# Moving two groups of transposes behind key and value matmuls in a cross-attention tile loop

### What does this kernel compute?

```python
def _L0_xattn_ref(query, key, value, spatial_bias, directional_bias, key_padding_mask, attn_mask, Wq, bq, Wk, bk, Wv, bv, Wo, bo):
    q = (query @ Wq.T + bq).reshape(B, T, H, D).transpose(0, 2, 1, 3)
    k = (key @ Wk.T + bk).reshape(B, S, H, D).transpose(0, 2, 1, 3)
    v = (value @ Wv.T + bv).reshape(B, S, H, D).transpose(0, 2, 1, 3)
    scores = jnp.einsum('bhtd,bhsd->bhts', q, k) * scale
    scores = scores + attn_mask[None, None, :, :]
    scores = jnp.where(pad, -jnp.inf, scores)
...
    probs = jax.nn.softmax(scores, axis=-1)
    out = jnp.einsum('bhts,bhsd->bhtd', probs, v)
    out = out.transpose(0, 2, 1, 3).reshape(B, T, E)
    return out @ Wo.T + bo

x = x + _L0_xattn_ref(_layernorm(x, axis=-1), ctx_1024, ctx_1024, ..., mask_BxS2_bf0, fside_SxS2_0, ...)
```

### What was edited?

In TensorE's step of the first stage, group 2 of the transposes moves from before `keys(p, pp, 1)` (six matmuls of 512 columns) to behind it, and group 6 from before the last part of the value projection (six matmuls of 256 columns) to behind it. No instruction is added or removed.

```diff
@@ -718,11 +718,10 @@
                     mm.then_inc(q_done, 1)
                 if live(a):
                     transposes(a, 1)
-                if live(a):
-                    transposes(a, 2)
                 if live(p):
                     keys(p, pp, 1)
                 if live(a):
+                    transposes(a, 2)
                     transposes(a, 3)
                 if live(e):
                     if live(p):
@@ -752,11 +751,10 @@
                     values(p, pp, 1, (0,))
                 if live(a):
                     transposes(a, 5)
-                if live(a):
-                    transposes(a, 6)
                 if live(p):
                     values(p, pp, 1, (1,))
                 if live(a):
+                    transposes(a, 6)
                     transposes(a, 7)
                     if live(p):
                         pe.wait_ge(v_ready, 2 * p + 1)
```

### What did one profiled run look like?

The page is one execution under the profiler, slowest core; times in us unless marked ns, Lnnn a source line. Parts: engine busy times, 40 slices in busy tenths (PEclk is TensorE's granted clock), DMA queues, the critical chain, the costliest instruction groups (busy, mean ns, idle before and its releaser), DMA issues. The chain is left out here.

```text
span 2265.0 us, 58237 instructions
## 1 busy us (share of the span) xinstructions
PE 2064.5 (91%) x19590; PEld 1573.3 (69%) x19591; DVE 1478.8 (65%) x4201; ACT 1150.6 (51%) x2573; POOL 979.3 (43%) x1089
## 2 busy tenths in 40 slices
PE   6999999999899989998999999988978988787776
PEld 5898888889699986565566666657757877633333
DVE  5888888888566664883333333335876777687876
ACT  4777777777444443275222222225444555466664
POOL 4555445555200003343666666643223344226664
PEclk9999999999789898999999999998979999999997
DMA  4111100011000013050222222228630000000001
GB/s 142 34 33 41 31 31 31 31 31 50 2 11 9 9 15 110 0 204 19 82 86 87 87 88 83 89 67 297 243 113 10 8 7 9 6 0 10 19 10 37
DMA packets 120639, 128.81 MB, mean 57 GB/s; under 512 B 77665, under 2 KB 95202, under 8 KB 119266
## 3 DMA queue, kind: packets, MB, share of 16 engines
q1 hardware_dynamic: 105122, 87.12, 12.4%
q0 software_dynamic: 13824, 37.77, 5.2%
q10 hardware_dynamic: 1600, 2.72, 0.3%
HBM read 96.11 MB, written 27.26 MB: 54 GB/s over the span
## 5 line engine op out<-in xcount | busy, mean ns | idle before, releaser
L544 ACT ACTIVATE xa_prob<-xa_neg_s,xa_neg_max 128x256 f32<-128x256 f32 x512 | 228.8, 501 | 140.7 <-DVE xa_neg_max L421 140.5
L1927 PE MATMUL ex_ps_h<-moew_w,ex_xT 128*128 x576 | 273.1, 597 | 1.6 <-DVE ex_xT L1975 1.6
L1975 DVE COPY ex_xT<-ex_ps_x 128x256 f32<-128x256 f32 x144 | 61.1, 424 | 247.3 <-PE ex_ps_x L1934 247.3
L421 DVE CUSTOM_DVE_ANT_0 xa_neg_s<-xa_ps_s,xa_mask 128x256 f32<-128x256 f32 x512 | 193.5, 420 | 34.8 <-PE xa_ps_s L621 32.0
L1906 POOL DMA_INDIRECT ex_xg<-xn_rows,moe_in_row x144 | 139.6, 970 | 105.5 <-PE ex_ps_x L1934 96.5
L1960 ACT ACTIVATE ex_act_g<-ex_ps_h 128x256 f32<-128x256 f32 x144 | 55.2, 383 | 234.7 <-PE ex_ps_h L1927 234.7
L1911 POOL DMA_INDIRECT expert_outs<-moe_y,moe_out_row x144 | 142.1, 987 | 60.9 <-ACT moe_y L1964 59.1
L1941 PE MATMUL ex_ps_y<-moew_xw,ex_gT 128*128 x576 | 148.4, 380 | 1.2 <-DVE ex_gT L1985 1.2
L1927 PEld LDWEIGHTS ex_ps_h<-moew_w,ex_xT 128*128 128x128 f32 x576 | 98.7, 191 | 72.0 <-issue 72.0
L2564 PE MATMUL ff_ps_y<-ffw_h,ffw_tap 128*128 128x512 f32 x256 | 127.3, 620 | 14.8 <-DVE ff_y L2422 14.7
L368 POOL TENSOR_TENSOR xa_qz<-xa_q,xa_in_pair 128x256 fp32r<-128x256 f32 x128 | 74.5, 613 | 140.8 <-DVE xa_q L469 140.8
(11 more groups left out here) (325 smaller groups left out, 5401.6 us busy)
## 6 DMA issues: line engine op xcount, KB each, us to landing
xa_ctxT<-in_ctxT_dram SPq DMA_DIRECT2D x32, 512.0 KB, 3.5
xb_ctx_rows<-in_ctx_rows_dram SPq DMA_DIRECT2D x32, 512.0 KB, 3.7
xb_expert_y<-expert_outs SPq DMA_DIRECT2D x32, 512.0 KB, 4.6
moew_w<-in_moe_w_dram SPq DMA_DIRECT2D x8, 1024.0 KB, 11.8
xn_rows<-rs_xn SPq DMA_DIRECT2D x8, 512.0 KB, 2.9
moew_xw<-in_moe_w_dram SPq DMA_DIRECT2D x8, 512.0 KB, 20.5
out_dram<-g_x SPq DMA_DIRECT2D x7, 512.0 KB, 2.9
g_x<-in_x_dram SPq DMA_DIRECT2D x2, 1536.0 KB, 14.4
```

The costliest lines, as they stand in the source:

```text
L421: ins = nc.vector.tensor_tensor_reduce(neg_s[:, u % 4, g, :], ps_s[j][:, g * S:(g + 1) * S], mask[:, b, :], -1.0, 3e38, ALU.add, ALU.min, ...
L544: ins = nc.scalar.activation(prob[:, u % 4, i, :], neg_s[:, u % 4, i, :], ACT.Exp, bias=neg_max[:, u % 4, i:i + 1], scale=-1.0)
L1927: mm = nc.tensor.matmul(ps_h[1 - par][:, :], xT[:, 1 - par, k, :], c.w1[:, own, k, :], start=(k == 0), stop=(k == KC - 1))
```

### What were the times without the change?

| what | value |
|---|---|
| time, median of 3 runs | 2266.83 us (2258.17 to 2269.28) |
| profiled execution, its own time | 2266.83 us |
| its span in the trace | 2265.0 us |
| TensorE matmul busy | 2064.5 us (91%) |
| TensorE weight load busy | 1573.3 us (69%) |
| VectorE busy | 1478.8 us (65%) |
| ScalarE busy | 1150.6 us (51%) |
| GpSimd busy | 979.3 us (43%) |
| mean granted TensorE clock | 0.954 |

### Faster or slower?

Run time went up by 0.99%.

The changed kernel takes 2288.07 us (median; 2286.78 to 2291.79) against 2266.66 us before: 21.4 us more, a ratio of 1.0099 with a 95% interval of 1.0082 to 1.0117. The prediction was 2273 us, 2265 to 2281. The span of the profiled execution grew from 2265.0 to 2287.8 us, at a mean granted clock of 0.954 and 0.953. All of it arises in the first stage: the polynomial attention's first transposes start at 616.7 us before and at 639.9 us after (23.2 later), and the end is 22.8 later. One of the ten runs of the last kernel under Experiments took 5161.35 us, against 2269.68 to 2271.99 us for the other nine, and is left out of its median.

What follows compares the result with a forecast made beforehand. The prediction took TensorE to bound the first stage, the cross attention, and added 31 x 0.24 = 7 us to 2266.8 us for 2274 us. It predicted 2273 us, 8 times in 10 between 2265 and 2281.

Steps and rivals of the forecast that it cites:

- The same instructions run in another order, and nothing is removed: TensorE, first stage: key and value matmuls moving ahead of a transpose group have no wait to fill; no instruction is removed.
- The copy of group 2: First half of the change: scores wait for ScalarE's copy, starting at 414.6 instead of 414.38; 0.2 to 0.28 us new wait.
- The second half: Group 6 ends near 404.56, ScalarE reaches its copy at about 404.7 anyway: nothing added, the 0.28 us wait stays.
- None of it hidden: First stage: 31 steps hold both parts, 31 x 0.24 = 7 us, all of it paid as TensorE is the bound.
- The rival, 2287 us: Transposes land 0.2 us later than drawn, both halves lose that: 31 x (0.24 + 0.4) = 20 us; slower by over 0.5%: 0.25.

Runs made afterwards that it cites:

- the last kernel under Experiments: Kernel before the change, with the queries projected ahead of group 0's transposes and scaled ahead of normalising the earlier tile's heads: 2270.45 us, ratio 1.0020.

### Why was the prediction wrong?

**The main cause.** Group 2 of the transposes had been filling a wait, the wait was left open when it moved, and its time was then paid elsewhere. The loss is 21.4 us, and 0.73 us in each of 31 tile steps accounts for it. Of this, 0.43 us is group 2 itself. Before, it stood between the query projection and the second key projection, which writes over the queries' PSUM bank and so has to wait until VectorE has read them. The key projection starts 3.96 us after the transposes of xn, the normalised input, in both kernels: taking four transposes out from ahead of it moved nothing forward. What had been free work now runs behind the keys on the engine that bounds the stage. With the queries made and read earlier in the changed kernel, the distance fell to 3.42 us and the time to 2270.0 us, 18.1 us back. The same edit in the kernel before gave 2270.5 us, so with early queries the change costs nothing that can be measured. The other 0.30 us is the wait for ScalarE's copy of group 2, which the next scores overwrite: with group 2 put in the middle of the key projection this wait vanished and the kernel took 2279.1 us, 9.0 us back.

**"The same instructions run in another order, and nothing is removed": this step failed.** The prediction said that the key and value matmuls that move ahead of a transpose group have no wait to fill, and that the order is free of cost except at the score bank. The first is true, but what matters is the reverse: whether the moved transposes had been filling a wait. Its sum kept the end of group 3 at 414.34 us with group 2 added ahead of it; that holds only if the keys start 0.43 us earlier, at about 411.8, once group 2 has left. Measured from the transposes of xn they did not start earlier at all, and the sum had no term for that: 0.24 us a step was forecast where 0.73 was paid. The prediction read the key matmuls' row, which has no idle time, as TensorE running at its own pace, and never asked what the key projection waits for when nothing stands before it. The code names it (`pe.wait_ge(q_scaled, p + 1)`), and the trace of the kernel before had it too. VectorE scales the queries from 411.58 for 0.60 us, to 412.18, and the keys start at 412.24, 0.06 us later. The weight loads of that projection waited 0.16 us each for the same line.

**The copy of group 2: right, a little small.** Forecast were 0.2 to 0.28 us of new wait for each step, because the next scores wait for that copy. The wait read 0.23 us in the trace, the stretch from keys to scores grew by 0.30 beyond the transposes' own 0.43, and 9.0 / 31 = 0.29 us came back when the wait was taken away. The forecast's term, 31 x 0.24 = 7 us, gives 2274 us and not the 2273 it ends on, which changes nothing.

**The second half, group 6: right.** Forecast was no cost for moving group 6 behind the value projection, and with group 6 alone put back the kernel took 2288.5 us against 2288.1. From the second scores to the next first ones it is 9.01 us in both kernels. ScalarE reaches that copy behind an exponential and another copy anyway.

**"None of it hidden", in 31 steps: right.** The delays add up to the end of the stage, and the later stages only shift: their first transposes start 23.2 us later, the end is 22.8 us later.

**The rival, 2287 us, met the time but not the reason.** It had both halves lose 0.2 us more through copies that land late. The copy of group 2 started 0.03 us after its transposes' drawn end, and the second half lost nothing: its number was right by chance.

The Trainium skill, page Perfetto Trace Analysis, section Optimization Strategy, says to look for the gaps on the limiting engine and to find which semaphore each one waits for. In this case the trace of the kernel before shows no gap at the matmuls in question, and the wait was there all the same, 0.16 us on the weight loads.

### What carries over to other kernels?

An engine without gaps can still be held by a gate, a wait that other work happens to fill: before an instruction is moved away from a place, compute when the one behind it could start without it, from its waits and the end of each releaser, and do the same at the place it goes to. A start that follows closely on another engine's end, 0.06 us here, is a hint of a gate that has just been filled. It is no more than a hint: with the queries made early in the changed kernel, the keys started 0.05 us after VectorE's end (416.18 and 416.13), and the weight loads showed no wait. The weight-load rows tell the two apart. Here, work that filled such a wait was free there and cost its 0.43 us a step elsewhere on the bounding engine. And the price of a place holds only while the gate stands: with the queries early, moving the same group cost nothing.

### What did the runs show of the hardware that was not expected?

The idle time in a matmul row is less than the wait costs. The key projection's row says 0.36 us, but with the queries made and read earlier its start came forward by 0.53 us against group 1 of the transposes (0.96 us behind it, then 0.43), and the kernel gained 18.1 us / 31 = 0.58 us a step. The weight loads' row, 0.60 us each, was nearer. The matmul row counts from the drawn end of the last transpose, and four transposes that are drawn 0.60 us long let the next work start after 0.43. The Trainium skill, page Perfetto Trace Analysis, section Tensor Engine Instruction (MATMUL, LD_WEIGHTS), says that the end time of such instructions is an estimate and not observed. These traces fit: starts give consistent sums, and drawn ends overlap the starts behind them by 0.17 us (0.60 - 0.43).
